# A second batch of gathers moved between rounds, filler matmuls in the opening, four more split units in the last rounds

### What does this kernel compute?

```python
B, F, D = (1024, 39, 16)
e = jnp.stack([tbl_0[ids[:, 0]], ..., tbl_38[ids[:, 38]]], axis=1)      # B x 39 x 16
def _cin(x, Ws, bs):
    h = x
    for i, (W, b) in enumerate(zip(Ws, bs)):
        z = jnp.einsum('bfd,bgd->bfgd', x, h)
        cur = jax.nn.relu(jnp.einsum('bfgd,fgl->bld', z, Wr) + b[None, :, None])
        if i != n - 1:
            h = cur[:, :L // 2]
            direct = cur[:, L // 2:]
        else:
            direct = cur
        outs.append(direct)
    return jnp.concatenate(outs, axis=1).sum(-1)
z = _cin(e, [W0, W1, W2], [b0, b1, b2])
h = jnp.concatenate([z, dense_ctx], axis=1)
h = jnp.maximum(h @ W_top1 + b_top1, 0.0)
h = jnp.maximum(h @ W_top2 + b_top2, 0.0)
y = h @ W_top3
```

### What was edited?

Kind G holds for units 12 and 19 from round 25 on and for units 3 and 8 from round 26 on, which were F; their rounded weights are made in round 25. In round 0 the G units below 16 become D. GpSimd issues 26 of the second batch's 39 gathers ahead of round 0, all but four of them only once SyncE has issued the xs load of step 2, and the other 13 between the units of round 0. TensorE runs 28 matmuls of the identity with itself after the first three transposes. VectorE's subtraction in rounds -3 and -2 comes one unit behind the product instead of two. The tile `last` has one buffer instead of two.

```diff
--- before.py
+++ after.py
@@ -40,7 +40,10 @@
 LOOP = 8
 LOOPED = (1, 25)
 NZ, NH, NL = 8, 4, 4
-LAG_SUB = 2
+
+LATE_A, LATE_C = (3, 8), (12, 19)
+LATE = LATE_C + LATE_A
+LATE_FROM = 25
 
 
 def present(r, u):
@@ -52,8 +55,16 @@
 
 
 def kind(r, u):
+    if (r >= LATE_FROM and u in LATE_C) or (r > LATE_FROM and u in LATE_A):
+        return "G"
+
     k = KINDS[u]
-    return "D" if k == "G" and r < 0 else k
+    return "D" if k == "G" and (r < 0 or (r == 0 and u < 16)) else k
+
+
+def lag(r):
+
+    return 1 if r < -1 else 2
 
 
 ORDER = [(r, u) for r in range(FIRST, LAST + 1) for u in range(UNITS) if present(r, u)]
@@ -102,6 +113,8 @@
 SPLIT_RUNS = [runs([u for u in PAIRED if (u < A_END) == (w == 0) and KINDS[u] != "F"]) for w in range(2)]
 FULL_RUNS = [runs([u for u in PAIRED if (u < A_END) == (w == 0) and KINDS[u] == "F"]) for w in range(2)]
 FIRST_FIELDS = 32
+EARLY_FIELDS, BETWEEN = 4, 26
+WARM = 28
 
 
 def cin_tower(nc, dense, ids, tables, w_top1, b_top1, w_top2, b_top2, w_top3, w0, w1, w2, b0, b1, b2, out):
@@ -134,7 +147,7 @@
         zh = sb("zh", [P, NH, 2 * N], F32R)
         zl = sb("zl", [P, NL, 2 * N], F32R)
         direct = [sb(f"direct{i}", [P, N]) for i in range(2)]
-        last = [sb(f"last{i}", [P, N]) for i in range(2)]
+        last = sb("last", [P, N])
         zq = sb("zq", [P, 2, P, PER_B])
         zs = sb("zs", [P, 2, B])
         dT = sb("dT", [7 * DN, B])
@@ -149,6 +162,8 @@
         wf = sb("wf", [P, nf, 2, L])
         wh = sb("wh", [P, UNITS - nf, 2, L], F32R)
         wl = sb("wl", [P, UNITS - nf, 2, L], F32R)
+        wh_late = sb("wh_late", [P, len(LATE), 2, L], F32R)
+        wl_late = sb("wl_late", [P, len(LATE), 2, L], F32R)
 
         def full_at(u):
             return KINDS[:u].count("F")
@@ -225,6 +240,7 @@
         turned = sem("turned")
         xc_copied = sem("xc_copied")
         xT_written = [sem(f"xT_written{i}") for i in range(2)]
+        x_begun = sem("x_begun")
         xs_loaded = [sem(f"xs_loaded{i}") for i in range(4)]
         xr_loaded = [[sem(f"xr_loaded{i}_{k}") for k in range(3)] for i in range(2)]
         xq_loaded = [sem(f"xq_loaded{i}") for i in range(2)]
@@ -291,16 +307,23 @@
                 nc.gpsimd.tensor_tensor(zl[0:n, SNUM[r, u] % NL, :], z[0:n, z_slot(r, u), :],
                                         zh[0:n, SNUM[r, u] % NH, :], ALU.subtract).then_inc(lo_pool, 1)
 
+            def weight_lo_late(n):
+                pool.wait_ge(w_hi, HI_OPS + n + 1)
+                nc.gpsimd.tensor_tensor(wl_late[:, n, :, :], wf[:, full_at(LATE[n]), :, :], wh_late[:, n, :, :],
+                                        ALU.subtract).then_inc(w_lo, 1)
+
             def round_(r, j=0):
 
                 b = (r + 7) // 4
                 part = (r + 7) % 4
                 gathers = list(range(F * part // 4, F * (part + 1) // 4)) if 1 <= r <= 24 else []
+                if r == 0:
+                    b, gathers = 1, list(range(BETWEEN, F))
                 if gathers and r == 1:
                     pool.wait_ge(gathered_first, 16 * FIRST_FIELDS)
                     pool.wait_ge(gathered[0], 16 * (F - FIRST_FIELDS) + 16 * F * j)
                     load_ids(2 + 2 * j, 0)
-                if gathers and part == 0:
+                if gathers and r > 0 and part == 0:
                     pool.wait_ge(turned, 4 * (b - 1) + 8 * j)
                     pool.nop(nofuse=True)
                 spread = [u for u in range(UNITS) if present(r, u)]
@@ -308,7 +331,9 @@
                 for n, u in enumerate(spread):
                     if kind(r, u) == "G":
                         subtract(r, u, j)
-                    if gathers and n == 2 and part == 0:
+                    if r == LATE_FROM and 2 <= u < 2 + len(LATE):
+                        weight_lo_late(u - 2)
+                    if gathers and r > 0 and n == 2 and part == 0:
                         pool.wait_ge(idx_loaded[b % 2], 16 * (b // 2) + 16 * j)
                         pool.nop(nofuse=True)
                     while f < len(gathers) and (n - 2) * len(gathers) >= f * (len(spread) - 2) and n >= 2:
@@ -329,7 +354,9 @@
             for f in range(F):
                 gather(f, 0, gathered_first if f < FIRST_FIELDS else gathered[0])
             pool.wait_ge(first_idx_loaded[1], 16)
-            for f in range(F):
+            for f in range(BETWEEN):
+                if f == EARLY_FIELDS:
+                    pool.wait_ge(x_begun, 1)
                 gather(f, 1, gathered[1])
             round_(0)
             with pool.Fori(0, 3) as j:
@@ -449,6 +476,7 @@
             for p in range(4):
                 sp.wait_ge(z_ready, NUM[-2, C_END + p] + 1)
                 load_xs(2, p)
+            sp.sem_inc(x_begun, 1)
             for k in range(3):
                 load_xr(1, 1, k)
             load_xq(1, 1)
@@ -599,7 +627,7 @@
                 dve.wait_ge(read2, s + 1 + LOOP * j)
                 if s >= PER_B and s % PER_B == 0:
                     dve.wait_ge(allB, s // PER_B + 2 * j)
-                sum_d(last[s % 2], 1, s, j, sumB, allB, s // PER_B + 2 * j)
+                sum_d(last, 1, s, j, sumB, allB, s // PER_B + 2 * j)
 
             def round_(r, j=0):
                 behind = []
@@ -616,9 +644,9 @@
                         sum_direct(r, j)
                     if u == 13 and r >= 1:
                         sum_last(r - 1, j)
-                    if NUM[r, u] >= LAG_SUB:
-                        lo = ORDER[NUM[r, u] - LAG_SUB]
-                        if kind(*lo) == "D":
+                    for back in (1, 2):
+                        lo = ORDER[NUM[r, u] - back] if NUM[r, u] >= back else None
+                        if lo is not None and lag(lo[0]) == back and kind(*lo) == "D":
                             subtract(*lo, j)
 
             for r in range(FIRST, 1):
@@ -715,11 +743,14 @@
                         act.wait_ge(sumA, s - 1 + LOOP * j)
                 take(i, h2, curM[r % 2], bias1, read1, direct[s % 2][H:P, :])
 
+            def weight_hi_late(n):
+                nc.scalar.activation(wh_late[:, n, :, :], wf[:, full_at(LATE[n]), :, :], ACT.Copy).then_inc(w_hi, 1)
+
             def take2(s, j):
                 act.wait_ge(z_used, NUM[s, C_END - 1] + 1 + ZU * j)
-                if s >= 2:
-                    act.wait_ge(sumB, s - 1 + LOOP * j)
-                relu(last[s % 2][:, :], curM[(s + 1) % 2][:, :], bias2[:, :], read2)
+                if s >= 1:
+                    act.wait_ge(sumB, s + LOOP * j)
+                relu(last[:, :], curM[(s + 1) % 2][:, :], bias2[:, :], read2)
 
             def round_(r, j=0):
                 if r == -2:
@@ -734,6 +765,8 @@
                         copy_emb((r + 3) // PER_B, j)
                     if u == 2 and 0 <= r <= STEPS - 4:
                         copy_xc(r + 3, j)
+                    if r == LATE_FROM and 2 <= u < 2 + len(LATE):
+                        weight_hi_late(u - 2)
                     if u == A_END - 1 and r == -1:
                         for i in range(7):
                             take0(r, i, j)
@@ -817,19 +850,25 @@
                                               start=start and i == 0, stop=stop and i == n - 1)
                 else:
                     h, l, w = SNUM[r, u] % NH, SNUM[r, u] % NL, split_at(u)
+                    w_low, w_high = wl, wh
+                    if KINDS[u] == "F":
+                        w, w_low, w_high = LATE.index(u), wl_late, wh_late
+                        if r <= LATE_FROM + 1:
+                            pe.wait_ge(w_hi, HI_OPS + w + 1)
+                            pe.wait_ge(w_lo, LO_OPS + w + 1)
                     pe.wait_ge(hi_ready, SNUM[r, u] + 1 + SU * j)
                     for a in range(n):
                         rows = rows_of(u, a)
                         cols = slice(a * N, (a + 1) * N)
-                        nc.tensor.matmul(cur[:, :], wl[rows, w, a, :], zh[rows, h, cols], start=start and a == 0, stop=False)
-                        nc.tensor.matmul(cur[:, :], wh[rows, w, a, :], zh[rows, h, cols], start=False, stop=False)
+                        nc.tensor.matmul(cur[:, :], w_low[rows, w, a, :], zh[rows, h, cols], start=start and a == 0, stop=False)
+                        nc.tensor.matmul(cur[:, :], w_high[rows, w, a, :], zh[rows, h, cols], start=False, stop=False)
                     if kind(r, u) == "G":
                         pe.wait_ge(lo_pool, POOL_LO[r, u] + 1 + GU * j)
                     else:
                         pe.wait_ge(lo_dve, DVE_LO[r, u] + 1 + DU * j)
                     for a in range(n):
                         rows = rows_of(u, a)
-                        mm = nc.tensor.matmul(cur[:, :], wh[rows, w, a, :], zl[rows, l, a * N:(a + 1) * N],
+                        mm = nc.tensor.matmul(cur[:, :], w_high[rows, w, a, :], zl[rows, l, a * N:(a + 1) * N],
                                               start=False, stop=stop and a == n - 1)
                 mm.then_inc(z_used, 1)
 
@@ -866,6 +905,9 @@
```

(3 more changed lines are left out.)

### Where does the old version spend its time?

One profiled execution on the slowest core, in us unless ns is written; L12 is line 12 of the kernel. 1 busy time (PEld: TensorE's weight loads), 2 busy tenths in 40 slices (PEclk: granted clock), 3 DMA queues, 4 the chain that ended last, 5 costly groups with the idle time before them and its releaser, 6 DMA issues.

```text
span 1311.5 us, 16444 instructions
## 1 busy us (share of the span) xinstructions
PE 1236.9 (94%) x3980; PEld 724.9 (55%) x3980; DVE 1044.0 (80%) x937; ACT 719.7 (55%) x903; POOL 1000.6 (76%) x605
## 2 busy tenths in 40 slices
PE   0189999999999999999999999999999999999999
PEld 0145565555555655555556555555565556565545
DVE  2088788988888889988888899888888988879831
ACT  1136556565565565655655656556556666556442
POOL 7776688988888889888888898888888965556621
PEclk9989999999999999999999999999999999999999
DMA  9297455666544556665445566655555555544100
GB/s 182 55 214 166 108 114 124 140 144 144 120 114 107 119 123 140 143 143 119 119 106 117 123 140 144 143 119 115 115 115 117 140 141 142 135 116 126 27 0 1
DMA packets 103455, 157.98 MB, mean 120 GB/s; under 512 B 20954, under 2 KB 33131, under 8 KB 103245
## 3 DMA queue, kind: packets, MB, share of 16 engines
q1 hardware_dynamic: 93179, 154.16, 50.9%
q0 software_dynamic: 10176, 2.70, 2.4%
HBM read 152.91 MB, written 6.19 MB: 121 GB/s over the span
## 4 chain that ended last, share of the span: by engine, by line
PE 55%; POOL 21%; issue 19%; DVE 2%; DMA 2%; ACT 1%; SPq 0%; POOLq 0%; DVEq 0%; ACTq 0%
PE curM L815 26%; POOL zl L291 12%; POOL emb L280 9%; PE curM L832 7%; PE curM L824 6%; PE curM L825 6%; PE curY L815 5%; DVE z L528 2%; PE h L910 1%; DMA xr<-xT 1%; PE curY L825 1%; PE curY L824 1%; PE curY L832 1%; DMA xs<-xT 0%; ACT h L687 0%
## 5 line engine op out<-in xcount | busy, mean ns | idle before, releaser
L291 POOL TENSOR_TENSOR zl<-z,zh 128x1024 fp32r<-128x1024 f32 (+1 forms) x281 | 673.1, 2400 | 225.4 <-ACT zh L660 217.1
L528 DVE TENSOR_TENSOR z<-xr,h 128x1024 f32<-128x1024 f32 x576 | 668.5, 1210 | 19.6 <-PE curM L815 13.9
L815 PE MATMUL curM<-z,wf 128*128 128x512 f32 (+2 forms) x1290 | 582.8, 600 | 0.0
L660 ACT ACTIVATE zh<-z 128x1024 fp32r<-128x1024 f32 (+1 forms) x352 | 367.9, 1054 | 288.5 <-DVE z L528 248.3
L280 POOL DMA_INDIRECT emb<-in_tbl_dram,idx x312 | 323.4, 1036 | 68.0 <-issue 56.7
L824 PE MATMUL curM<-zh,wl 128*128 128x512 f32 (+1 forms) x642 | 345.5, 538 | 5.6 <-ACT zh L660 4.5
L815 PEld LDWEIGHTS curM<-z,wf 128*128 128x128 f32 (+2 forms) x1290 | 227.0, 188 | 211.9 <-issue 189.7
L581 DVE TENSOR_TENSOR zl<-z,zh 128x1024 fp32r<-128x1024 f32 (+1 forms) x71 | 136.3, 1919 | 161.1 <-ACT zh L660 161.1
L825 PE MATMUL curM<-zh,wh 128*128 128x512 f32 (+1 forms) x642 | 252.1, 393 | 0.0
L832 PE MATMUL curM<-zl,wh 128*128 128x512 f32 (+1 forms) x642 | 204.7, 400 | 4.8 <-POOL zl L291 2.4
L824 PEld LDWEIGHTS curM<-zh,wl 128*128 128x128 f32 (+1 forms) x642 | 121.7, 190 | 79.3 <-issue 49.6
(11 more groups left out here) (97 smaller groups left out, 354.8 us busy)
## 6 DMA issues: line engine op xcount, KB each, us to landing
xr<-xT SPq DMA_DIRECT2D x384, 192.0 KB, 6.1
xs<-xT SPq DMA_DIRECT2D x288, 156.0 KB
xq<-xT SPq DMA_DIRECT2D x64, 256.0 KB, 5.6
emb<-in_tbl_dram,idx POOLq DMA_INDIRECT x312, 6.2
xs<-xT SPq DMA_DIRECT2D x64, 78.0 KB
xT<-xc SPq DMA_DIRECT2D x32, 78.0 KB
xr<-in_L_rec_W_dram SPq DMA_DIRECT2D x16, 144.0 KB, 6.8
xT<-xc SPq DMA_DIRECT2D x32, 40.0 KB
```

What stands on the lines that cost most here:

```text
L291: nc.gpsimd.tensor_tensor(zl[0:n, SNUM[r, u] % NL, :], z[0:n, z_slot(r, u), :], zh[0:n, SNUM[r, u] % NH, :], ALU.subtract).then_inc(lo_poo ...
L528: return nc.vector.tensor_tensor(z[:, slot, :].rearrange("p (a n) -> p a n", a=2), x, h, ALU.mult)
L660: nc.scalar.activation(zh[0:n, SNUM[r, u] % NH, :], z[0:n, z_slot(r, u), :], ACT.Copy).then_inc(hi_ready, 1)
L815: mm = nc.tensor.matmul(cur[:, :], wf[rows, full_at(u), a, :], z[rows, z_slot(r, u), a * N:(a + 1) * N], start=start and i == 0, stop=stop ...
```

### What were the times without the change?

| what | value |
|---|---|
| median of 3 runs (lowest, highest) | 1313.26 us (1313.24, 1315.99) |
| the profiled execution's own time | 1313.34 us |
| its span | 1311.5 us |
| PE busy | 1236.9 us, 94% |
| DVE busy | 1044.0 us, 80% |
| POOL busy | 1000.6 us, 76% |
| ACT busy | 719.7 us, 55% |

### What did the forecast say?

The prediction took TensorE to bound the last rounds: 1313.3 us less 7.4 us (8.4 us saved, 1 us off for bursts), plus 0 for the opening, gives 1305.9 us, range 1300.5 to 1311.

### What happened to the run time?

Run time went up by 0.61%.

| | before | changed |
|---|---|---|
| median (lowest, highest), 10 runs each | 1314.9 us (1313.24, 1317.92) | 1322.9 us (1321.58, 1325.15) |
| span of the profiled execution | 1311.5 us | 1320.2 us |
| PE, DVE, ACT, POOL busy in it | 1236.9, 1044.0, 719.7, 1000.6 us | 1240.8, 1062.6, 745.2, 1058.3 us |

The changed kernel takes 1.0061 times the time of before (95% interval 1.0049 to 1.0072): it is slower by 8.0 us. More runs of the kernel before put its median at 1314.9 us, where the prediction started from 1313.3 us.

The account below looks back on a forecast made before the run.

Parts of the forecast that it names:

- The saving on TensorE: Rounds 25 to 31: each of 24 units going from F to split saves TensorE 0.35 us, 8.4 us in all.
- GpSimd's 13 subtractions: Late full rounds: 13 subtractions of 2.40 us, 31.2 us, fit in about 35.6 us; 1 us taken off for bursts.
- the way to end slower: GpSimd's bursts stall TensorE over 1.4 us per late round, VectorE and late gathers cost 5 us: 1317 us; slower, chance 0.05.
- The opening comes out at about zero: Opening through round 1: gains from filler matmuls and fewer early gathers cancel losses from VectorE and late gathers.
- a loss of 2 to 3 us: Rounds 0 and 1: six more VectorE subtractions, and late gathers that can hold the embeddings' copy, cost 2 to 3 us.
- a gain of 2 to 3 us: Ahead of round 0: filler matmuls bring at most 1 to 2 us, fewer gathers beside first x loads about 1 us.
- The sum: Whole kernel: 1313.3 us before, less 7.4 us late gain, plus 0 for the opening, gives 1305.9 us.

Follow-up runs that it names:

- The opening part alone: The changed kernel without the late split units and the making of their weights: 1316.43 us, 1.0017 of before.

### Why was the prediction wrong?

**The main cause.** The change turns four F units (contracted in full f32) into split units, for which TensorE needs zh, rounded by ScalarE, and zl, subtracted by GpSimd. It is slower because ScalarE hands over the zh of these late split units too late. ScalarE works in program order; its copy of the transposed block xc stood between the rounding of unit 2 and that of unit 3 and waits for TensorE's transposes behind unit 1. Moving only this copy behind unit 5's rounding, from round 25 on, took the changed kernel from 1322.9 to 1309.5 us, from 8.0 us slower than before to 5.2 us faster (ratio 0.9966, interval 0.9955 to 0.9978). In the kernel with the late split units alone, the opening as before, it took 1320.4 to 1308.2 us.

The Trainium skill, page "PSUM — Partial Sum Buffer", section "Engine vs sequencer instructions", states that the queues of ScalarE, VectorE and GpSimd are strict FIFO. The trace agrees: ScalarE was idle for 5.6 us ahead of the copy in round 27 and started the next rounding 0.5 us behind the copy's start.

**What changed around that copy.** Before the change it stood there as well, waited 7.86 us in round 27 and cost nothing. Behind the transposes TensorE had unit 2, whose zl was ready, and unit 3 as an F unit: 1.37 + 1.72 = 3.1 us of work before it touched unit 4, and another 0.9 us before it needed unit 4's zl, which VectorE made in 1.23 us. The change made unit 3 a split unit, with its zl from GpSimd. Now TensorE needs that zl 1.37 + 0.9 = 2.3 us behind the transposes, and it comes at 1133.2 us, 4.1 us behind their end at 1129.1 us (0.5 us to the next rounding, 1.05 us rounding, 2.4 us subtraction, and the handovers). Having started late, GpSimd could not catch up. It worked 17.62 us without a gap on seven subtractions (units 3 to 13), so the six behind unit 3's took 15.2 us, while TensorE has 7 x 1.37 us of split units and 4.69 us of F units, 14.3 us, from needing the zl of unit 3 to needing that of unit 13. In the kernel with the late split units alone, with GpSimd's subtractions of these units cut to a quarter of their columns, the time came to 1312.0 us, 8.4 us less. So GpSimd's time is a large part of the loss, but only behind the late start: with all of GpSimd's work in place and the copy moved, TensorE was busy for 90.00 of 90 us.

**The saving on TensorE, 24 units of 0.35 us, 8.4 us.** Right as a size for TensorE's work. With the copy moved a full late round took 35.5 to 35.6 us instead of 36.98, four times 0.35 us less, and the late split units alone gained 6.6 us (1314.8 to 1308.2 us). Most of the other 1.8 us are two waits for GpSimd in round 30, 1.12 and 0.50 us.

**GpSimd's 13 subtractions, 31.2 us, fit into a round of 35.6 us, with 1 us taken off for bursts.** This is the step that failed. The busy time did fit, but the check compared totals of a round and not when each zl could be begun. The term was 1 us and measured 14: instead of gaining 8.4 us less 1 the late split units alone lost 5.6 us, and 8.4 + 5.6 = 14.0 us. From the transposes of round 26 to those of round 28 each round took 3.4 us longer than with the copy moved (38.95 against 35.55 us). The sentence on the way to end slower named these stalls, but put them down to GpSimd's bursts; the late handover by ScalarE, which the runs showed in their place, is in no step of the prediction.

**The opening comes out at about zero.** The opening part alone took 1316.4 us against 1314.8 us (ratio 1.0017, interval 1.0007 to 1.0026), a loss of 1.7 us. The prediction set a loss of 2 to 3 us, from VectorE and the late gathers together, against a gain of 2 to 3 us ahead of round 0. The loss was sized too small: the distance of the transposes of rounds 0 and 1 grew by 3.6 us, from 37.0 to 40.6 us. VectorE was busy for 40.53 of 41 us there, and with its six new subtractions cut to an eighth of their columns the distance went back to 36.9 us and the kernel to 1312.3 us. The late gathers did not hold the transposes by way of the copy of the embeddings, as was feared: in the opening part alone the copy ended 2.7 us before TensorE needed it. But the first subtraction of round 1 stood behind the last of them on GpSimd, and TensorE waited 0.9 us for it; with VectorE's subtractions short this wait was gone. The gain was sized about right. Behind the transposes of round 1 the opening part alone runs as long as the kernel before (1160.7 and 1160.5 us in the traces), so a net loss of 1.7 us with 3.6 us lost in round 0 leaves an estimated 2 us gained ahead of round 0. Single traces show it only roughly: with the changed opening the transposes of round 0 start at 112.5, 112.8, 114.6 and 115.6 us, with the old one at 114.0, 114.4, 114.5 and 119.6 us. What the filler matmuls and the deferred gathers each bring was not taken apart.

**The sum.** The kernel took 17.0 us more than was predicted: 13.0 us are the late split units, 1.7 us the opening, and 1.6 us that the kernel before has a median of 1314.9 us over more runs, where the prediction started from 1313.3 us. The last 0.7 us are not explained.

### What carries over to other kernels?

Before work is moved to an engine with spare time, ask when its inputs can be there, not only whether the sum fits: follow the engine that hands them over, in its program order, and look for an instruction that waits for something late with the handovers behind it. Such a wait costs nothing as long as the engine that needs the result has other work, and one unit that turns from long and independent to short and dependent takes that cover away. Then first move the waiting instruction: one line was worth 13.4 us here, where the shorter work on TensorE could gain 8.4 us at best.

### What did the runs show of the hardware?

VectorE's subtraction of two SBUF tiles slowed down as GpSimd filled up. Between 1086 and 1180 us a VectorE subtraction took a median of 1223 ns in the kernel before, where GpSimd was idle for nearly all of its time, and 2546 ns (up to 3328 ns) in the changed kernel; the slowest GpSimd subtraction went from 2519 to 3398 ns. VectorE's products, which read one factor from PSUM, stayed at 1.21 us. VectorE's and GpSimd's instructions in round 27 of the changed kernel show one case: GpSimd's first subtraction of the seven runs from 1130.81 us for 2.4 us, and VectorE's begins inside it:

```profile
1131.72 2.55 DVE L609 TENSOR_TENSOR zl<-z,zh 128x1024 fp32r<-128x1024 f32 x1 [4.54 <-ACT zh L688]
```

It ends at 1134.27 us, about 1.1 us behind the end of GpSimd's, which is nearly its whole time when alone. The Trainium skill, page "SBUF — State Buffer", section "🔬 SBUF: two separate sides", states that a VectorE instruction with two SBUF inputs and a GpSimd instruction that reads SBUF share a port pair as an exclusive lock, so that the second one blocks until the first is done. By that rule VectorE's would end 1.22 us behind GpSimd's; the trace agrees to about 0.1 us.

GpSimd at 91% busy did not keep TensorE waiting: with the copy moved it worked 82.33 of 90 us, with TensorE at 90.00.
